# One encoder layer on eight cores: a new order of the work around the TensorE stream

**Profile.** One profiled execution on the slowest core, in us unless ns is written; L12 is line 12 of the kernel. 1 busy time (PEld: TensorE's weight loads), 2 busy tenths in 40 slices (PEclk: granted clock), 3 DMA queues, 4 the chain that ended last, 5 costly groups with the idle time before them and its releaser, 6 DMA issues.

```text
span 1683.7 us, 18803 instructions; the slowest of 8 cores (1671.9 to 1683.7 us)
## 1 busy us (share of the span) xinstructions
PE 1437.8 (85%) x6592; PEld 647.7 (38%) x6592; DVE 696.4 (41%) x1177; ACT 458.6 (27%) x643; POOL 254.2 (15%) x521
## 2 busy tenths in 40 slices
PE   0097985799778999999999999998954859999997
PEld 0043432344323444444444444443421324444443
DVE  1165616556555411212323333343453255555452
ACT  1044241442444211111221222221311323333331
POOL 3012322242222200000001111111231100000000
PEclk9998997899889999999999999999987879999999
DMA  9924383342333950121433339448758494444211
GB/s 180 205 53 137 134 148 94 91 166 94 88 113 119 224 107 1 69 82 65 111 105 101 105 106 179 123 138 163 186 155 198 126 266 131 127 129 135 73 53 50
DMA packets 231276, 207.54 MB, mean 123 GB/s; under 512 B 176912, under 2 KB 189200, under 8 KB 231184
## 3 DMA queue, kind: packets, MB, share of 16 engines
q1 hardware_dynamic: 190960, 102.53, 26.8%
q0 software_dynamic: 40224, 103.82, 20.7%
HBM read 104.90 MB, written 79.69 MB: 110 GB/s over the span
## 4 chain that ended last, share of the span: by engine, by line
PE 61%; DMA 16%; DVE 11%; issue 5%; POOL 3%; ACT 3%; SPq 1%; DVEq 0%; POOLq 0%; ACTq 0%
PE ps L399 14%; PE ps L750 13%; PE ps L691 12%; DMA AxnT<-xn 8%; PE ps L381 7%; PE ps L633 7%; PE ps L612 7%; DMA S_x<-xin 3%; PE ps L505 2%; DVE Axk L367 2%; DMA pT<-prow 2%; DVE bn L304 2%; DVE ps L424 2%; DMA CxnT<-S_xn 2%; DVE xin L426 2%
## 5 line engine op out<-in xcount | busy, mean ns | idle before, releaser
L750 PE MATMUL ps<-V,pT 128*128 128x512 bf16 x1056 | 241.0, 388 | 39.0 <-DMA pT<-prow 39.0
L691 PE MATMUL ps<-KT,qt 128*128 128x512 bf16 (+3 forms) x1152 | 236.3, 363 | 11.1 <-DMA qt<-S_q 11.1
L381 PE MATMUL ps<-Axk,AwkT 128*128 128x512 bf16 x512 | 115.4, 386 | 90.3 <-DVE Axk L367 84.3
L399 PE MATMUL ps<-AwvT,Akact 128*128 128x512 bf16 x512 | 127.3, 406 | 61.5 <-ACT Akact L391 39.3
L750 PEld LDWEIGHTS ps<-V,pT 128*128 128x128 bf16 x1056 | 104.5, 100 | 167.2 <-issue 51.4
L691 PEld LDWEIGHTS ps<-KT,qt 128*128 128x128 bf16 x1152 | 110.4, 98 | 131.2 <-issue 12.4
L322 ACT ACTIVATE xn<-xin,rs 128x1024 bf16<-128x1024 f32 x64 | 79.0, 1236 | 234.5 <-POOL rs L315 234.2
L775 DVE SCALAR_TENSOR_TENSOR x1t<-ps,sm,x1t 128x1024 f32<-128x1024 f32 x32 | 41.1, 1283 | 231.7 <-PE ps L750 226.6
L399 PE MATMUL ps<-CwvT,Ckact 128*128 128x512 bf16 x512 | 118.9, 386 | 19.0 <-DVE x2t L426 16.0
L399 PE MATMUL ps<-AwrT,Axr 128*128 128x512 bf16 x512 | 120.7, 390 | 11.0 <-ACT Akact L391 11.0
L703 DVE TENSOR_SCALAR_CACHE_REDUCE srow<-ps 128x512 f32<-128x512 f32 (+1 forms) x144 | 90.4, 645 | 87.6 <-PE ps L691 84.8
(11 more groups left out here) (71 smaller groups left out, 1343.4 us busy)
## 6 DMA issues: line engine op xcount, KB each, us to landing
S_x<-xin POOLq DMA_DIRECT2D x32, 512.0 KB, 4.8
S_xn<-xn POOLq DMA_DIRECT2D x64, 256.0 KB, 4.7
x1t<-S_x SPq DMA_DIRECT2D x32, 512.0 KB, 3.9
S_x<-x1t POOLq DMA_DIRECT2D x32, 512.0 KB, 2.9
x2t<-S_x SPq DMA_DIRECT2D x32, 512.0 KB, 4.1
out<-x2t POOLq DMA_DIRECT2D x32, 512.0 KB, 2.9
xin<-x SPq DMA_DIRECT2D x26, 512.0 KB, 4.1
S_q<-qst POOLq DMA_DIRECT2D x8, 1024.0 KB, 4.5
```

The source lines that it names most:

```text
L381: last = e.matmul(ps, wk[:, 1024 * ic + 128 * o:1024 * ic + 128 * o + 128], xk[:, 512 * ic:512 * ic + 512], start=(ic == 0), stop=(ic == 7))
L399: last = e.matmul(ps[:, 512 * h:512 * h + 512], acts[:, 512 * ic + 128 * m:512 * ic + 128 * m + 128], w[:, 1024 * ic + 512 * h:1024 * ic + ...
L691: last = e.matmul(ps[:, 0:N], qt[t % 4][:, 128 * ic:128 * ic + 128], KT[c][:, 512 * ic:512 * ic + N], start=(ic == 0), stop=(ic == 7))
L750: last = e.matmul(ps[:, 512 * h:512 * h + 512], tp[:, 128 * k:128 * k + 128], V[kt + k][:, 512 * h:512 * h + 512], start=(kt + k == 0), st ...
```

**Timings so far.**

| what | value |
|---|---|
| device time, median of 3 | 1687.95 us |
| profiled execution: own time, span | 1685.48 us, 1683.7 us |
| span of the cores | 1671.9 to 1683.7 us |
| busy PE (TensorE) | 1437.8 us (85%) |
| busy VectorE, ScalarE, GpSimd | 696.4, 458.6, 254.2 us |
| matmuls | 6592 |
| HBM read, written | 104.90 MB, 79.69 MB |
| VectorE: one `bn_stats`, one mix, one `mix_t1` | 0.68, 0.75, 2.30 us |
| VectorE: the two halves of a `gate` | 1.24 us each |
| ScalarE: one normalization | 1.24 us |

**Reference program.**

```python
x = x + 0.5 * ffn(layernorm(x))     # first FFN
x = x + attn(layernorm(x))          # causal, one score matrix over all 1024 features
x = x + 0.5 * ffn(layernorm(x))     # second FFN, same weights
# ffn(x): x_prev is x shifted down by one token (zeros first)
#   xr = mu_r*x + (1-mu_r)*x_prev;  xk = mu_k*x + (1-mu_k)*x_prev
#   sigmoid(xr @ W_r.T) * (square(relu(xk @ W_k.T)) @ W_v.T)
# attn(x): q, k, v = x @ w.T;  softmax(causal(q @ k.T / 8)) @ v @ w_o.T
```

**Change tried.**

- At the start the four tiles of block 0, and later the four of block 1, are transposed by TensorE and copied out by ScalarE, and block 0's mixes are done in parts. The weights lie in DRAM so that each partition's part is one run (the host lays them out), and load in that order behind the second input tile.
- The input is read twice: into 4 buffers `xL` for LayerNorm and into 6 buffers `xR` for the residual; before, it was read once into 10 buffers.
- From block 1 on, LayerNorm of block b+2 is done during block b, and the mixes of block b+1 likewise. The gate of a block's last tile is done in the next block.
- Both folds are done in stage 2, before `V` and before the queries, and their results stay in SBUF.
- In attention `AV` follows two tiles behind from tile 11 down. The transposes of the probabilities and the loads are issued in another order, and the second FFN's first `kT` products are strewn between the last tiles. Its weights and its first inputs are loaded earlier.
- In the second FFN the mixes, gates and loads are placed anew; the last tile is gated and stored in two halves. GpSimd issues the stores.

The diff, cut to its core (buffer addresses, the weights' layout and lines removed, which stand above, are left out):

```diff
+    def ld_xR(t, reads=()):
         if t < NT:
+            g.dma("sync", xR[t % NXR][:], x_t[t], f"xR_{t % NXR}", reads=reads)
+    def ld_xL(t, reads=()):
+        if t < NT:
+            g.dma("sync", xL[t % 4][:], x_t[t], f"xL_{t % 4}", reads=reads)
+    def ln1_src(t):
+        return xR[t] if t < 4 else xL[t % 4]
...
+    def ln1_b(t, k, pe=False):
...
+        ln_apply(ln1_src(t), k, xt)
         x3 = f1.x3((t // 4) % 2)
         m = t % 4
+        dst = x3[:, :, 16 + 128 * m:144 + 128 * m]
+        if not pe:
+            g.dma_t(dst, xt[:], f"xnt_{j}")
+            return
+        ps = bank()
+        pb = ps.bitcast(BF16)
+        def tr(e):
+            for q in range(8):
+                last = e.transpose(pb[:, 128 * q:128 * q + 128],
+                                   xt[:, 128 * q:128 * q + 128], idb[:])
+            return last
+        g.node("tensor", tr, reads=(xt[:], idb[:]), writes=(ps,))
+        p3 = pb.rearrange("p (c q) -> p c q", q=128)
+        g.node("scalar", lambda e: e.copy(dst, p3), reads=(ps,), writes=(dst,))
...
     def ln2_b(t, k):
...
+        ln_apply(xR[t % NXR], k, xt)
+        g.dma("gpsimd", sx1_t[t], xR[t % NXR][:], f"sx1_{t % NXR}",
+              writes=(f"x1_{t}",))
         g.dma("gpsimd", sxn2_t[t], xt[:], f"sxn_{j}", writes=(f"xn2_{t}",))
+        ld_xR(t + NXR - 1)
...
     for t in range(4):
...
+        ld_xR(t)
...
+    g.node("scalar", lambda e: e.activation(warm[:], nhalf[:], AF.Sigmoid),
+           reads=(nhalf[:],), writes=(warm[:],))
     g.node("gpsimd", lambda e: e.memset(tri[:], 0.0), writes=(tri[:],))
     g.node("gpsimd", lambda e: e.affine_select(
         tri[:], tri[:], [[-1, 128]], ALU.is_ge, -1e30, base=0,
         channel_multiplier=1), reads=(tri[:],), writes=(tri[:],))
+    f1.load(0, 0, 4, reads=(xR[1][:],))
+    for q in range(1, 4):
+        f1.load(0, q, 4)
+    for h in range(2):
+        f1.load(1, h, 2)
+    for h in range(2):
+        f1.load(2, h, 2)
+    for t in range(4, 8):
+        ld_xL(t, reads=(f1.wk[:, 6144:8192],) if t == 4 else ())
+    ld_xR(4)
...
     prev_col(0)
     for t in range(4):
+        ln1_b(t, ln1_a(t), pe=True)
+        f1.mix_t1(0, 128 * t, 128 * t + 128)
+        if t == 1:
+            for c in range(8):
+                f1.mix(0, f1.xk, muk, c, 0, 256)
     for c in range(8):
+        f1.mix(0, f1.xk, muk, c, 256, 512)
...
     late = None
     for b in range(NB):
         i, n = b % 2, (b + 1) % 2
+        more, more2 = b + 1 < NB, b + 2 < NB
+        if b == 0:
+            for c in range(8):
+                f1.mix(0, f1.xr[0], mur, c)
         for o in range(8):
             f1.kT(o)
+            if o == 0 and b > 0:
+                f1.gate(*late)
+                k3 = ln_stats(xR[(4 * b - 1) % NXR])
+            if b > 0:
+                if o == 1:
+                    ln2_b(4 * b - 2, k2)
+                    if more:
+                        prev_col(b + 1)
+                        f1.mix_t1(n)
+                if more and 2 <= o <= 5:
+                    for c in (2 * o - 4, 2 * o - 3):
+                        f1.mix(n, f1.xr[n], mur, c)
+                if o == 4:
+                    ln2_b(4 * b - 1, k3)
+        if b == 0:
+            r = [f1.rgate(0, m) for m in range(4)]
+            for t in range(4, 8):
+                ln1_b(t, ln1_a(t), pe=True)
+                ld_xL(t + 4)
+            prev_col(1)
+            f1.mix_t1(1)
         if more:
+            for c in range(8):
+                f1.mix(n, f1.xk, muk, c)
+        if b == 0:
+            for c in range(8):
+                f1.mix(n, f1.xr[n], mur, c)
+            ps = f1.out(0)
+            f1.gate(ps, r[0], xR[0])
+            k0 = ln_stats(xR[0])
+            ps = f1.out(1)
+            f1.gate(ps, r[1], xR[1])
+            k1 = ln_stats(xR[1])
+            ln2_b(0, k0)
+            ps = f1.out(2)
+            f1.gate(ps, r[2], xR[2])
+            k2 = ln_stats(xR[2])
+            ln2_b(1, k1)
+            for t in range(8, 12):
+                ln1_b(t, ln1_a(t))
+                ld_xL(t + 4)
+            late = (f1.out(3), r[3], xR[3])
+            continue
+        t0 = 4 * b
+        ln = 4 * b + 8
+        r0 = f1.rgate(i, 0)
+        r1 = f1.rgate(i, 1)
+        if more2:
+            ka, kb = ln1_a(ln), ln1_a(ln + 1)
+            ln1_b(ln, ka)
+            ld_xL(ln + 4)
+        ps = f1.out(0)
+        f1.gate(ps, r0, xR[t0 % NXR])
+        if more2:
+            ln1_b(ln + 1, kb)
+            ld_xL(ln + 5)
+        r2 = f1.rgate(i, 2)
+        k0 = ln_stats(xR[t0 % NXR])
+        if more2:
+            ka = ln1_a(ln + 2)
+        ps = f1.out(1)
+        f1.gate(ps, r1, xR[(t0 + 1) % NXR])
+        ln2_b(t0, k0)
+        r3 = f1.rgate(i, 3)
+        k1 = ln_stats(xR[(t0 + 1) % NXR])
+        if more2:
+            ln1_b(ln + 2, ka)
+            ld_xL(ln + 6)
+            kb = ln1_a(ln + 3)
+        ps = f1.out(2)
+        f1.gate(ps, r2, xR[(t0 + 2) % NXR])
+        ln2_b(t0 + 1, k1)
+        if more2:
+            ln1_b(ln + 3, kb)
+            ld_xL(ln + 7)
+        k2 = ln_stats(xR[(t0 + 2) % NXR])
+        late = (f1.out(3), r3, xR[(t0 + 3) % NXR])
         if b == 1:
...
+            ld_w(wA, "a_wv")
+            ld_w(wB, "a_woT")
...
+    f1.gate(*late)
+    k3 = ln_stats(xR[(NT - 1) % NXR])
+    ln2_b(NT - 2, k2)
+    ln2_b(NT - 1, k3)
+    for b in range(NB):
+        ld_KT(b)
+    fold(Nw, lambda ic, h: Nw[:, 4096 * h + 512 * ic:4096 * h + 512 * ic + 512])
+    ld_w(wA, "a_wq")
+    ld_w(wB, "a_wk")
...
+    fold(Mw, lambda ic, h: Mw[:, 4096 * h + 512 * ic:4096 * h + 512 * ic + 512])
...
         att[t] = (s4, pend, [])
+        while pend and live[0] < NPT:
             turn(t)
+        ld_q(t - 4)
...
             kt += nk
             live[0] -= 1
+            nxt = [u for u in att if att[u][1]]
             if nxt:
                 turn(nxt[0])
...
         g.dma("gpsimd", sxn3_t[t], xn_[:], f"sxn3_{t % 2}",
               writes=(f"xn3_{t}",))
...
+        ld_x1(t - 2)
...
+    wait_av = []
+    kcnt = 0
+    for t in range(NT - 1, -1, -1):
         QK(t)
+        wait_av.append(t)
+        while len(wait_av) > (1 if t > 11 else 2):
+            AV(wait_av.pop(0))
         if t == 23:
             for h in range(2):
+                f2.load(0, h, 2)
+        if t == 22:
+            ld_xn3(b7)
+        if t == 21:
             for h in range(2):
+                f2.load(2, h, 2)
+        if t == 16:
+            f2.mix_t1(i7)
+        if t == 14:
             for h in range(2):
+                f2.load(1, h, 2)
+        if t in (14, 13):
+            for c in range(4 * (14 - t), 4 * (14 - t) + 4):
+                f2.mix(i7, f2.xk, muk, c)
+        if t in (10, 9):
+            for c in range(4 * (10 - t), 4 * (10 - t) + 4):
+                f2.mix(i7, f2.xr[i7], mur, c)
+        if t == 10 and NB > 1:
+            ld_xn3(b7 - 1)
+        for _ in range({4: 1, 3: 1, 2: 1, 1: 2, 0: 1}.get(t, 0)):
+            f2.kT(kcnt)
+            kcnt += 1
+        if t == 1:
+            for s in range(2):
+                ld_x2(s)
+    while wait_av:
+        AV(wait_av.pop(0))
+        f2.kT(kcnt)
+        kcnt += 1
+    while kcnt < 8:
+        f2.kT(kcnt)
+        kcnt += 1
+    for s in range(2, 8):
+        ld_x2(s)
+    def put(s, a=0, b=1024):
+        g.dma("gpsimd", out_t[seq[s]][:, a:b], x2[s % NX2][:, a:b],
+              f"out_{s % NX2}_{a}", writes=(f"out_{seq[s]}_{a}",))
+    late = None
+    late = None
     for j, b in enumerate(order):
         i = b % 2
+        more = j + 1 < NB
+        nb = order[j + 1] if more else 0
+        n = nb % 2
+        def pre_mix(k):
+            if more and k == 0:
+                f2.mix_t1(n)
+            if more and 1 <= k <= 4:
+                for c in (2 * k - 2, 2 * k - 1):
+                    f2.mix(n, f2.xr[n], mur, c)
         if j > 0:
             for o in range(8):
                 f2.kT(o)
+                if o == 0:
+                    f2.gate(*late)
+                    put(4 * j - 1)
+                    ld_x2(4 * j + 7)
+                if 1 <= o <= 5:
+                    pre_mix(o - 1)
+        else:
+            for k in range(5):
+                pre_mix(k)
+        s = 4 * j
+        r0 = f2.rgate(i, 0)
         if more:
+            for c in range(8):
+                f2.mix(n, f2.xk, muk, c)
+            if j + 2 < NB:
+                ld_xn3(order[j + 2])
+        r1 = f2.rgate(i, 1)
+        ps = f2.out(0)
+        f2.gate(ps, r0, x2[s % NX2])
+        put(s)
+        ld_x2(s + 8)
+        r2 = f2.rgate(i, 2)
+        ps = f2.out(1)
+        f2.gate(ps, r1, x2[(s + 1) % NX2])
+        put(s + 1)
+        ld_x2(s + 9)
+        r3 = f2.rgate(i, 3)
+        ps = f2.out(2)
+        f2.gate(ps, r2, x2[(s + 2) % NX2])
+        put(s + 2)
+        ld_x2(s + 10)
+        xt = x2[(s + 3) % NX2]
+        if more:
+            late = (f2.out(3), r3, xt)
+        else:
+            ps = pair()
+            for h in range(2):
```

(208 more changed lines are left out.)

127 lines of the change are left out of this document (25 added, 102 removed).

**Estimate beforehand.** TensorE was taken to bound the kernel: about 1415 us of matmuls plus idle 55 at the start, 20 in block 0, 15 around attention's end and 10 at the tail make 1515; VectorE's 5 gives 1520 us, range 1490 to 1565.

**Effect.** Faster: a run takes 8.1% less time than it did.

The changed kernel takes 1552.28 us (median of 4, 1549.42 to 1554.95), the kernel before 1687.95 us (median of 3): a ratio of 0.919, interval 0.916 to 0.922. The prediction said 1520 us, 1490 to 1565. Executions that took clearly longer because the cores of one die ran at a lower granted clock are left out of these times and ratios, and where that befell the trace of an experiment, that of both parts of attention undone, cores 4 to 7 are read.

What follows compares the result with a forecast made beforehand.

Steps and rivals of the forecast that it cites:

- TensorE bounds the kernel, and its rate is that of stage 2: Whole kernel: TensorE is the limit; 6592 matmuls at stage 2's rate (512 in 110.51 us) take about 1415 us.
- The folds only move: The folds, done in stage 2 after the change: they change place only; no gain or loss was given.
- The start at 55 us, with some 9 us for a tile: Start: each tile passes through TensorE's transposes in about 9 us, first matmul near 55 us, 30 us earlier.
- Block 1's transposes cost some 20 us: First FFN, second block: its transposes cost back some 20 us, standing in TensorE's own order.
- The first FFN's waits for its activations vanish: First FFN: with LayerNorm and DMA transposes a block ahead, 50.2 us of waits vanish almost wholly.
- the lead of a block covers the stores and loads behind the fold weights: First FFN: a block's lead covers the 28.96 us store behind the fold weights, which held TensorE 22.3 us.
- About 10 of 39 us of waits for transposed probabilities stay: Attention: two tiles of distance leave about 10 of the 39.0 us TensorE waits for transposed probabilities.
- the earlier loads take the other waits of attention's end: Attention's end: earlier loads take most of the other 30 us of waits.
- The way to the slower side: First FFN: input's second reading and fold weights hold stores 29 us in seven blocks, about 1723 us; slower had chance 0.02.
- The 5 us for a tight VectorE: First FFN: VectorE, busy about 38 of 41 us a block, adds perhaps 5 us.
- A tail of 10 us: End of the kernel: TensorE stays idle for 10 us.

**Why the range held and the point was 32 us low.**

The forecast was 1520 us, 1490 to 1565; the kernel took 1552.3 us, 1687.95 before. The main cause of the gain is that TensorE lost much of its idle time at three places: it stood idle for 245.9 us before and 126.9 after. Undoing the change at each place shows it. (1) Attention's last 15 tiles with the first block of the second FFN took 242.6 us before and 176.5 after. Putting the second FFN's loads and first mixes back to their late places cost 37 us of this again, following one tile behind instead of two 18 us, both together 50.5; about 13 us were not taken apart. (2) The start: the first `kT` came at 84.3 us before and at 47.1 after; with the four tiles transposed by DMA again it came at 90 us. (3) The first FFN's steady blocks took 51 to 58 us before and 41.4 after; with the old order of LayerNorm, mixes and gates put back, the kernel took 1637.6 us. The other 16.3 us of the gain are busy time: in attention's end the same products ran at a mean granted clock of 0.85 before and of 0.95 after.

Point by point:

- *TensorE bounds the kernel, and its rate is that of stage 2.* Right: its busy time was forecast at 1415 us and is 1421.5. The working is not quite the number, though: 6592 matmuls at 110.51 us for 512 make 1423 us, and with that the sum would be 1528. The miss is mostly idle time: 127 us of the profiled span against about 105; 6.5 us are busy time, and 3.9 lie between that span and the median time.
- *The folds only move.* Right: folds and stage 2 took 277.7 us together before and 276.4 after.
- *The start at 55 us, with some 9 us for a tile.* The first `kT` came at 47.1: a tile takes 7.4 us, and 10.8 where eight mixes stand between.
- *Block 1's transposes cost some 20 us, because they stand in TensorE's own order.* Right in size, 23.6 us, but only 13.6 in this way: four waits of 2.4 us and four transposes of 1 us. The other 10 us are waits of the next `kT` for banks that late gates hold; on VectorE these gates stand behind block 1's mixes.
- *The first FFN's waits for its activations vanish.* Right: 50.2 us became 0.6.
- *The step that failed: that the lead of a block covers the stores and loads behind the fold weights.* It does not. TensorE waited 9.7 us in block 1 and 23.4 in block 2 on the profiled core, 33.2 together where none was forecast. That is the largest term of the miss; a start 8 us shorter than forecast gave a part of it back, which is luck. The lead of the transposes is not a block: in blocks 3 to 5, where nothing disturbs them, the first of a block is asked for 21 to 24 us and the last only 6 to 9 us before VectorE starts the mixes that need them. In block 1 all were late before any fold weight was asked for, since block 0's gates stand ahead of them on VectorE. In block 2 the last was asked for 0.6 us behind the 8 MB of weights on the profiled core and took 32.75 us, where an undisturbed one takes 2.73. On four cores it was asked for 1.4 to 1.7 us ahead of them, took 6.1 to 6.6 us, and block 2 had no such wait; on two of these a store held the queue instead and TensorE waited 10.5 and 11.1 us in block 3. With the weights asked for in block 4, stage 1 was 22 us shorter on the median core and the profiled execution took 1535.6 us; the wait in block 1, 8 to 11 us, stayed.
- *About 10 of 39 us of waits for transposed probabilities stay, and the earlier loads take the other waits of attention's end.* 16.7 us stayed. With one tile of distance instead of two they were 30.8, so the second tile took 14 us and the rest of the change 8. The other waits, about 30 us, fell to 1.7; with the loads put back late, 12.0 us of them, for a residual tile of the second FFN, were back.
- *The way to the slower side: stores held by the input's second reading and the fold weights, 29 us in each of seven blocks.* It came once, behind the fold weights: on two cores a store took 27 us, which left 10.5 and 11.1 us of waits in block 3. On the profiled core blocks 3 to 7 run back to back at 41.4 us, with the input read twice and a DMA share of 0.5 to 0.8 in blocks 3 to 6. The 5 us for a tight VectorE did not come either: it was busy for at most 36 of 41 us in these blocks.
- *A tail of 10 us.* 12.1 from the end of the last matmul, 11.0 before: the halves did not shorten it. Nor did the new order of the second FFN gain anything behind its first block, which took 301.1 us before and 302.4 after.

The Trainium skill, "DMA: Bandwidth & Descriptors", section "Issuing engines are not separate DMA queues", states that transfers started by different engines run on the same 16 DMA engines and interleave. By that rule a weight load of GpSimd can slow a transpose of Sync, and the trace agrees: 32.75 us beside the burst, 2.73 without it.

With the old order of stage 1 put back into the changed kernel, this stage took 482.7 us, 50 more than in the old kernel (432.1 us without the folds). So the 32.5 us by which stage 1 became shorter are not the worth of the order alone. One reason may be that the folds in the old stage 1 covered the LayerNorm of the block behind them: block 4 then took 41.4 us. That is argued from the trace, not tested.

**What to carry to other kernels.**

Ask of each in-order queue how long before its use the last item of a stage is asked for: that is the lead, not the number of buffers. A burst of weights should be asked for some us behind the last urgent small transfer, or where its consumer has slack; here TensorE waited 23 us where the burst was asked for just before that transfer and some 11 us, a block later, where it came 1.5 us behind it. Where two stages meet, look first at the loads of the next stage: moving them forward was worth twice what a deeper pipeline inside attention gave.

**What was not expected of the hardware.**

A DMA transpose of one 128x1024 bf16 tile took 2.73 us undisturbed, 29.95 us beside the weight loads at the start (in the run that transposed the first tiles by DMA), and 32.75 us behind a burst of 8 MB. On TensorE eight transposes of 128x128 together took 1.01 us in the timeline and the copy out by ScalarE 1.02 us, in the same stretch of crowded DMA. The Trainium skill, "TensorE: Matmul & The Clock Gate", section "Part 4: PE-mode transpose", gives some 275 to 390 ns for one such transpose; single records here show 216 to 314 ns, but they overlap, so eight cost less than four such times.
